# Softmax sums turned to columns by fp32 products and their inverses spread by TensorE, in a transformer layer on eight cores

## The edit

After the change, TensorE turns the sums of each pair into columns of A_PS with eight fp32 products against a cell of ones, VectorE inverts them there and splits each inverse into two bf16 parts, and TensorE spreads the parts over 64 partitions each with the identity (sixteen bf16 products into A_PS). VectorE divides from A_PS. The four transfers of sums and inverses of a pair go, with the HBM scratch, `dcol`, `dinv`, `rinv` and two of the four `un` buffers. The columns are made in the second slot after the pair's last, the spreading in the third (later for some pairs of chunks 1 and 3, as before, where the buffer is still read). Both steps join the order of A_PS's users (`a_mm`, `a_red`). The fill allows for them with 7.0 in one slot; the filler `rest` goes and `val` pieces move. VectorE may read a fill result before the second round of a slot. The last pair's steps stand in the tail, after 24 and 48 fill matmuls. Converted weights are waited for in groups of five instead of four.

```diff
-C_EPS, C_LNQ = 0, 1
+C_EPS, C_LNQ, C_SUM = 0, 1, 2
...
+    cells[63:65, C_SUM] = 1.0
...
-MAIN = (group("val", 2, range(5, 8)) + group("val", 3, range(5)) + group("wo", 0, range(8)) + norm2(0)
-        + group("val", 3, range(5, 8)) + [("rest", 0, 0)] + gate_up(0) + group("down", 0, range(6))
+MAIN = (group("val", 2, range(5, 8)) + group("val", 3, range(1)) + group("wo", 0, range(8))
+        + group("val", 3, range(1, 3)) + norm2(0) + group("val", 3, range(3, 8)) + gate_up(0) + group("down", 0, range(6))
...
+    if n in PAIR_END:
+
+        cost += 7.0
...
+PAIR_END = {slot_of_pair(G) + NK[G // 8] + 1 for G in range(8 * NCH - 1)}
...
-INVERT = {slot_of_pair(G) + NK[G // 8] + 4: G for G in range(8 * NCH - 1)}
...
 def divide_slot(G):
-    s = slot_of_pair(G) + NK[G // 8] + (11 if G < 7 else 9 if G == 7 else 12)
+    s = slot_of_pair(G) + NK[G // 8] + 2
     if G // 8 == 1:
         s = max(s, slot_end(("wo", 0, 7)) + 1)
+    elif G // 8 == 3:
+        s = max(s, slot_end(("wo", 1, 7)) + 1)
     return s
...
+SPREAD_AT = {divide_slot(G): G for G in range(8 * NCH - 1)}
+COLUMNS_AT = {divide_slot(G) - 1: G for G in range(8 * NCH - 1)}
...
 def un_buf(G):
-    return G % 4 if G < 8 else G % 2
+    return G % 2
...
-CGRP = 4
+CGRP = 5
...
-            def sums_to_columns(G):
-                b = G % 2
-                u = un[un_buf(G)]
-                e.wait_ge(un_ev, G + 1)
-                if G >= 2:
-                    e.wait_ge(den_inv, G - 1)
-                e.dma_start(out=dcol[b][:, 0:4], in_=u[64:65, 0:512]).then_inc(ld_dcol[b], 16)
-                e.dma_start(out=dcol[b][:, 4:8], in_=u[63:64, 512:1024]).then_inc(ld_dcol[b], 16)
-
-            def inverses_out(G):
...
-            def inverses_in(G):
...
+            def turn_sums(G, na):
+
+                u = un[un_buf(G)]
+                e.wait_ge(un_ev, G + 1)
+                e.wait_ge(a_red, na)
+                for j in range(4):
+                    e.matmul(A_PS[:, j:j + 1], u[64:65, j * 128:(j + 1) * 128], cells[64:65, C_SUM:C_SUM + 1],
+                             start=True, stop=True)
+                for j in range(4):
+                    mm = e.matmul(A_PS[:, 512 + j:513 + j], u[32:64, 512 + j * 128:512 + (j + 1) * 128],
+                                  cells[32:64, C_SUM:C_SUM + 1], start=True, stop=True)
+                mm.then_inc(a_mm, 1)
+
+            def spread_inverses(G, na):
+
+                e.wait_ge(d_split, G + 1)
+                e.wait_ge(a_red, na)
+                for hh in range(2):
+                    for j in range(4):
+                        to = A_PS[64 * hh:64 * hh + 64, hh * 512 + j * 128:hh * 512 + (j + 1) * 128]
+                        for part in range(2):
+                            x = part * 8 + hh * 4 + j
+                            mm = e.matmul(to, parts[:, x:x + 1].to_broadcast([128, 64]), ident,
+                                          start=(part == 0), stop=(part == 1))
+                mm.then_inc(a_mm, 1)
...
+                if n in COLUMNS_AT:
+                    turn_sums(COLUMNS_AT[n], na)
+                    na += 1
+                if n in SPREAD_AT:
+                    spread_inverses(SPREAD_AT[n], na)
+                    na += 1
+                for _ in range(middle(n), POS[n + 1]):
                     next(fill)
...
-            for _ in fill_units(TAIL):
+            fill = fill_units(TAIL)
+            for _ in range(24):
+                next(fill)
+            turn_sums(8 * NCH - 1, na)
+            for _ in range(24):
+                next(fill)
+            spread_inverses(8 * NCH - 1, na + 1)
+            for _ in fill:
                 pass
...
-            def invert_sums(G):
-                b = G % 2
-                e.wait_ge(ld_dcol[b], 32 * (G // 2 + 1))
-                if G >= 2:
-                    e.wait_ge(st_dinv[b], 16 * (G // 2))
-                e.reciprocal(dinv[b], dcol[b]).then_inc(den_inv, 1)
...
+            def invert_columns(G, na):
+                k = G
+                e.wait_ge(a_mm, na + 1)
+                e.reciprocal(pinv.rearrange("p (a j) -> p a j", a=2),
+                             A_PS.rearrange("p (a t) -> p a t", a=2)[:, :, 0:4]).then_inc(a_red, 1)
+                e.wait_ge(a_red, na + 1)
+                e.tensor_copy(parts[:, 0:8], pinv).then_inc(d_high, 1)
+                e.wait_ge(d_high, k + 1)
+                e.tensor_sub(parts[:, 8:16], pinv, parts[:, 0:8]).then_inc(d_split, 1)
...
+            def divide_spread(G, na):
+                c, p = G // 8, G % 8
+                to = attn_of(c)[p]
+                e.wait_ge(a_mm, na + 1)
+                wait_attn(c)
                 u = un[un_buf(G)]
-                e.tensor_mul(to[0:64, :], u[0:64, 0:512], rinv[b][0:64, :])
-                e.tensor_mul(to[64:128, :], u[64:128, 512:1024], rinv[b][64:128, :]).then_inc(nrm, 1)
+                e.tensor_mul(to[0:64, :], u[0:64, 0:512], A_PS[0:64, 0:512])
+                e.tensor_mul(to[64:128, :], u[64:128, 512:1024], A_PS[64:128, 512:1024]).then_inc(a_red, 1)
```

More of the change, by code:

```diff
@@ L133, in round_width @@
     return (qt + 1) * 128 if rd == G // 8 else 512
-MMS = {"val": 8, "wo": 8, "mean": 8, "sq": 8, "gate": 8, "up": 8, "down": 24, "rest": 14}
+MMS = {"val": 8, "wo": 8, "mean": 8, "sq": 8, "gate": 8, "up": 8, "down": 24}
 def group(kind, c, ms):
@@ L209, with middle, read_end @@
     READ_AT[slot_end(_key, LATE.get(_key[0], 0))].append(_key)
+def middle(n):
+    return POS[n] + (POS[n + 1] - POS[n]) // 2
+def read_end(key):
+    return END[key] + LATE.get(key[0], 0)
 RSTD_AT = {slot_end(("sq", c, 0)) + 1: c for c in range(3)}
@@ L218 @@
 assert all(slot_end(("gate", c, 0), -7) >= slot_end(("sq", c, 0)) + 6 for c in range(3))
-INVERT = {slot_of_pair(G) + NK[G // 8] + 4: G for G in range(8 * NCH - 1)}
 def divide_slot(G):
-    s = slot_of_pair(G) + NK[G // 8] + (11 if G < 7 else 9 if G == 7 else 12)
+    s = slot_of_pair(G) + NK[G // 8] + 2
     if G // 8 == 1:
         s = max(s, slot_end(("wo", 0, 7)) + 1)
-    return s
-DIVIDE = {divide_slot(G): G for G in range(8 * NCH - 1)}
-assert len(DIVIDE) == 8 * NCH - 1
-assert all(slot_end(("wo", c, 0)) >= divide_slot(8 * c + 7) for c in range(3))
+    elif G // 8 == 3:
+        s = max(s, slot_end(("wo", 1, 7)) + 1)
+    return s
+SPREAD_AT = {divide_slot(G): G for G in range(8 * NCH - 1)}
+COLUMNS_AT = {divide_slot(G) - 1: G for G in range(8 * NCH - 1)}
+assert all(slot_end(("wo", c, 0), -7) >= divide_slot(8 * c + 7) + 1 for c in range(3))
+SPREAD_NO = {}
+_at = N_PRO
+for _n in range(NSLOT):
+    _at += len(ROUND_AT[_n]) + (_n in COLUMNS_AT)
+    if _n in SPREAD_AT:
+        _at += 1
+        SPREAD_NO[SPREAD_AT[_n]] = _at
+SPREAD_NO[8 * NCH - 1] = _at + 2
+N_A = _at + 2
 def un_buf(G):
-    return G % 4 if G < 8 else G % 2
+    return G % 2
 def un_before(G):
     return max((g for g in range(G) if un_buf(g) == un_buf(G)), default=None)
-assert all(divide_slot(un_before(G)) < slot_of_pair(G) + NK[G // 8] for G in range(4, 8 * NCH))
+assert all(divide_slot(un_before(G)) < slot_of_pair(G) + NK[G // 8] for G in range(2, 8 * NCH))
 SMALL_AT = {}
@@ L252 @@
         SMALL_AT.setdefault(MAX_SLOT[_G] + 3, []).append(("rows", _G))
[L253 to L256, removed]
 assert all(MAX_SLOT[G] + 6 <= slot_of_pair(G) for G in range(3, 8 * NCH))
@@ L267 @@
 PRO_ROUNDS = [[]] * 8 + [[r] for r in range(4)] + [[4 + 2 * j, 5 + 2 * j] for j in range(4)]
-TURN = [6, 7, 2, 3, 0, 1, 4, 5]
+TURN = [6, 7, 0, 1, 2, 3, 4, 5]
 BANK_OF = {}
 _used = [0] * 8
-for _k, _key in enumerate(x for x in PRO + STAGE0 + MAIN if x[0] != "rest"):
+for _k, _key in enumerate(x for x in PRO + STAGE0 + MAIN):
     _b = 6 + _k % 2
@@ L349, in build @@
     wscr = nc.dram_tensor("wscr", [80, 128, 1024], BF16).ap()
-    rscr = nc.dram_tensor("rscr", [2, 2, 512], F32).ap()
     BASE = 16896
@@ L368, in build @@
     U = X + RING * 2048
-    rinv = [sb(f"rinv_{i}", [128, 512], F32, U + 8192 + i * 2048) for i in range(2)]
     AT = U + 12288
@@ L380, in build @@
     act_g = [sb(f"actg_{i}", [128, 512], F32, L + 4096 + i * 2048) for i in range(2)]
-    un = [sb(f"un_{i}", [128, 1024], F32, (U + i * 4096 if i < 2 else L + (i - 2) * 8192)) for i in range(4)]
+    un = [sb(f"un_{i}", [128, 1024], F32, U + i * 4096) for i in range(2)]
     rsq = [sb(f"rsq_{k}", [128, 512], BF16, L + k * 1024) for k in range(8)]
@@ L420, in build @@
     mrow = [sb(f"mrow_{i}", [128, 128], BF16, CO + 2368 + i * 256) for i in range(2)]
-    dcol = [sb(f"dcol_{i}", [128, 8], F32, CO + 2880 + i * 32) for i in range(2)]
-    dinv = [sb(f"dinv_{i}", [128, 8], F32, CO + 2944 + i * 32) for i in range(2)]
+    pinv = sb("pinv", [128, 8], F32, U + 10240)
+    parts = sb("parts", [128, 16], BF16, U + 10272)
     ident = sb("ident_sb", [128, 128], BF16, CO + 3008)
@@ L454, in build @@
     ld_qrow = [sem(f"ld_qrow{i}") for i in range(4)]
-    ld_dcol = [sem(f"ld_dcol{i}") for i in range(2)]
-    st_dinv = [sem(f"st_dinv{i}") for i in range(2)]
```

(81 more changed lines are left out.)

## The computation

```python
_d["L0_attn_x"] = jax.random.normal(..., (8, 2048, 1024), dtype=_x0.dtype)

def _L0_attn_ref(x, Wq1, Wk1, Wq2, Wk2, Wv, Wo, bo):
    ...
    A1 = jnp.einsum('bnhr,bmhr->bhnm', q1, k1)
    A2 = jnp.einsum('bnhr,bmhr->bhnm', q2, k2)
    logits = A1 * A2 * SCALE
    causal = jnp.triu(jnp.ones((n, n), dtype=bool), 1)
    logits = jnp.where(causal[None, None], -jnp.inf, logits)
    attn = jax.nn.softmax(logits, axis=-1)
    out = jnp.einsum('bhnm,bmhd->bnhd', attn, v).reshape(b, n, c)
    return out @ Wo.T + bo

def _L0_ffn_ref(x, w_gate, w_up, w_down):
    ...
    h = jax.nn.silu(gate) * up          # hidden width 3072
    return jnp.einsum('bsh,dh->bsd', h, wd)

x = x + _L0_attn_ref(_layernorm(x, axis=-1), ...)
x = x + _L0_ffn_ref(_layernorm(x, axis=-1), ...)
```

## The kernel as it stood

| | |
|---|---|
| time before | 1172.07 us, median of 2 runs (1168.24 to 1175.9) |
| profiled execution | 1176.68 us; span of its slowest core 1175.1 us |
| spans of the eight cores | 1124.5 to 1175.1 us |
| granted TensorE clock of the eight cores | 0.962 to 0.986 of full speed |
| TensorE busy | 1036.2 us (88%) |
| VectorE busy | 591.5 us (50%) |
| ScalarE busy | 516.9 us (44%) |
| chain of waits that ended last | TensorE 61%, DMA 16%, VectorE 7%, issue 6%, sync queue 4% |

### Profiler output for the unedited kernel

The page is one execution under the profiler, slowest core; times in us unless marked ns, Lnnn a source line. Parts: engine busy times, 40 slices in busy tenths (PEclk is TensorE's granted clock), DMA queues, the critical chain, the costliest instruction groups (busy, mean ns, idle before and its releaser), DMA issues.

```text
span 1175.1 us, 20000 instructions; the slowest of 8 cores (1124.5 to 1175.1 us)
## 1 busy us (share of the span) xinstructions
PE 1036.2 (88%) x6112; PEld 426.0 (36%) x6112; DVE 591.5 (50%) x744; ACT 516.9 (44%) x676; POOL 243.8 (21%) x282
## 2 busy tenths in 40 slices
PE   3697765876798899998999999999999999899998
PEld 1343322332333333333333333333333334344443
DVE  4455455465755455567765565567655411351211
ACT  2553433533454455345555555345555563133310
POOL 5440100002332222001222211003122220043320
PEclk9899888988899899999999999999999999899999
DMA  7978569856587886453443433551433344655553
GB/s 195 235 124 140 69 86 156 143 77 106 83 156 142 140 146 144 128 162 83 110 108 86 137 92 90 145 155 54 145 91 91 93 117 123 183 146 151 153 170 116
DMA packets 96089, 148.96 MB, mean 127 GB/s; under 512 B 34154, under 2 KB 38762, under 8 KB 94442
## 3 DMA queue, kind: packets, MB, share of 16 engines
q10 hardware_dynamic: 48640, 86.01, 26.6%
q0 software_dynamic: 3280, 23.86, 16.0%
q1 hardware_dynamic: 44068, 37.81, 13.5%
HBM read 157.52 MB, written 29.49 MB: 159 GB/s over the span
## 4 chain that ended last, share of the span: by engine, by line
PE 61%; DMA 16%; DVE 7%; issue 6%; SPq 4%; ACT 3%; POOL 2%; ACTq 1%; DVEq 0%; POOLq 0%
PE ps L866 37%; PE ps L858 10%; PE ps L842 6%; DMA dcol<-un 5%; PE ps L825 4%; DMA rscr<-dinv 3%; DMA mrow<-mneg 3%; DMA xt<-xr 3%; DVE mpart L1138 3%; ACT Pt L1043 2%; PE ps L800 1%; DVE xn L1196 1%; SPq L584 1%; PE ps L770 1%; POOL cen L715 1%
## 5 line engine op out<-in xcount | busy, mean ns | idle before, releaser
L1138 DVE TENSOR_REDUCE mpart<-ps 128x2 f32<-128x1024 f32 (+2 forms) x320 | 340.5, 1064 | 229.2 <-PE ps L825 141.7
L1043 ACT ACTIVATE Pt<-ps 128x1024 bf16<-128x1024 f32 (+1 forms) x320 | 286.4, 895 | 235.1 <-PE ps L812 116.7
L866 PE MATMUL ps<-xn,ring 128*128 128x512 bf16 x1536 | 366.5, 382 | 4.9 <-DVE actg L1217 3.8
L866 PEld LDWEIGHTS ps<-xn,ring 128*128 128x128 bf16 x1536 | 149.5, 99 | 185.5 <-issue 18.4
L720 POOL TENSOR_TENSOR h<-actg,upc 128x512 bf16<-128x512 f32 x96 | 121.7, 1268 | 378.4 <-ACT upc L1083 373.0
L858 PE MATMUL ps<-Pt,VO 128*128 128x512 bf16 (+3 forms) x640 | 178.7, 362 | 0.9 <-DVE actg L1217 0.4
L866 PE MATMUL ps<-h,ring 128*128 128x512 bf16 x768 | 177.3, 379 | 0.0
L825 PE MATMUL ps<-K,Q 33*128 33x512 bf16 (+3 forms) x640 | 115.6, 354 | 68.1 <-DVE mpart L1138 67.7
L842 PE MATMUL ps<-Q,K 33*128 33x512 bf16 (+3 forms) x640 | 115.8, 357 | 25.1 <-ACT Pt L1043 22.0
L1217 DVE SCALAR_TENSOR_TENSOR actg<-th,ps 128x512 f32<-128x512 f32 x96 | 66.0, 687 | 136.7 <-ACT th L1076 134.8
L866 PEld LDWEIGHTS ps<-h,ring 128*128 128x128 bf16 x768 | 74.5, 98 | 87.4 <-issue 1.4
(11 more groups left out here) (63 smaller groups left out, 562.1 us busy)
## 6 DMA issues: line engine op xcount, KB each, us to landing
ring<-wscr ACTq DMA_DIRECT2D x320, 256.0 KB, 3.4
xt<-xr SPq DMA_DIRECT2D x16, 512.0 KB, 8.6
rinv<-rscr SPq DMA_DIRECT2D x64, 128.0 KB, 4.6
resid<-xT SPq DMA_DIRECT2D x32, 256.0 KB, 5.1
out<-resid SPq DMA_DIRECT2D x32, 256.0 KB, 3.2
wscr<-wgT POOLq DMA_DIRECT2D x24, 256.0 KB, 7.3
wscr<-wuT POOLq DMA_DIRECT2D x24, 256.0 KB, 6.8
wscr<-wdT POOLq DMA_DIRECT2D x24, 256.0 KB, 6.9
```

Source lines behind the costliest of these rows:

```text
L866: mm = e.matmul(fb, ring[t % RING][:, k * 128:(k + 1) * 128], rhs[k], start=(first and k == 0), stop=(last and k == 7))
L1043: e.activation(Pt[n % 2].rearrange("p (a t) -> p a t", a=2)[:, :, off:512], S_PS.rearrange("p (a t) -> p a t", a=2)[:, :, off:512], AF.Exp ...
L1138: e.reduce_max(mpart[G % 2].rearrange("p (a x) -> p a x", a=2)[:, :, qt * 4 + rd:qt * 4 + rd + 1], A_PS.rearrange("p (a t) -> p a t", a=2) ...
```

## On the chip

Run time went up by 10.5%.

The changed kernel takes 1299.79 us (median of 12 runs) against 1176.0 us (10 runs) of the kernel before; the ratio is 1.105, 95% interval 1.101 to 1.109. In some executions the cores of one die show a lower clock than the other's and the time is longer (up to 1455.34 us for the changed kernel); the two medians count these, all ratios and the times given for the kernel with bf16 products leave them out. The forecast was 1161 us, with a range that ended at 1196.

What follows compares the result with a forecast made beforehand. From 118 to 330 us the chain through small sync-queue transfers and a low TensorE clock bind; from 330 us TensorE itself. 1172 - 55 + 50, and some 6 us less for the maxima's queue: 1161 us, 8 in 10 between 1128 and 1196.

Steps and rivals of the forecast that it cites:

- 8 us of gain from the clock: From 118 to 330 us, the clock recovers from 0.84 towards 0.98, saving some 8 us.
- the balanced fill would absorb a little of the new work: Beyond early idle time, which takes about a third of 32 us, balanced fill absorbs little more of TensorE's 62 us.
- two microseconds a pair are 62 us on TensorE, of which 50 are paid: Added TensorE products: 0.8 us turning and 1.2 us spreading per pair, 62 us in all, 50 us paid.
- the two extra users of the shared buffer cost about as much as VectorE's other lost waits give: Two extra users per pair of the shared PSUM buffer, about offset by VectorE's other lost waits; no net time.
- the removed transfers give 55 us, and 6 more for the queue: Four transfers per pair removed: 42 us VectorE waits, 8 clock, 5 tail; some 6 more from the maxima's freed queue.
- the 42 us from VectorE's waits: In the early stretch, VectorE's waits for sums and spread inverses go, saving 42 us.
- The rival that I named: Each fp32 product costs 0.3 us, 3.7 us a pair, fully paid from 330 us: about 1205 us; slower by over 2%, 0.20.

## Looking back

### Why the prediction was wrong

**The main cause: the changed kernel leaves TensorE idle just ahead of narrow products, and its clock falls nearly each time.** TensorE works through slots, and in each slot "fill" matmuls of the other layers stand between the steps of the attention; a cost for each slot decides how many. The change adds an allowance of seven fill matmuls (7.0, about 1.5 us) to the slot in which the sums are turned, and that empties it of fill in 28 of 31 cases. So TensorE waits, mostly 1.48 us, for VectorE's reduction of the maxima, and then runs eight fp32 products of one column each, 1.45 us at full clock. With this the granted clock falls to 0.50 (1.2 GHz), before the products have ended in most cases, and stays there for 3 to 4 us or for about 7 us. Among the last 21 pairs that happened with 18 of the 19 that have such a wait, and with neither of the two that have none, though their products were the same. With the slot's fill kept and put ahead of the products, and all of the products still there, the kernel took 1217.6 us instead of 1299.8: 82 us less (by the ratios, 1.021 and 1.105 to the kernel before, the difference is nearer 99). In the two profiled executions TensorE's busy time for the same 7136 matmuls fell by 55.7 us (1175.2 to 1119.5; the mean clock rose from 0.916 to 0.968) and its idle time by 29 us. The prediction had no term for this: it counted 8 us of gain from the clock and said that the balanced fill would absorb a little of the new work. But the allowance stood in the diff, and it could have been asked how many fill matmuls that slot keeps (none) and what then hides the 1.23 us reduction that the products must wait for (nothing).

**What brings the clock down is the whole thin stretch, not the products alone.** With bf16 products of 0.23 us behind the same wait, the clock still fell with 14 of the 19 pairs, but not for as long, and the kernel took 1232.5 us. With two of the eight fp32 products it was 13 pairs and 1236.4 us (one run). With all fp32 products and the wait covered by fill it was 2 pairs of 21, with 0.65 and 0.34 us of wait left. In the changed kernel the clock had fallen in three pairs 0.3 to 1.0 us before the first product, so the wait and what stands ahead of it can be enough; the products lengthen the stretch. The Trainium skill, "TensorE: Matmul & The Clock Gate", section "Part 1: The HAM clock gate", says that activity releases the throttle and that the rate is either full or half. The traces agree: over four microseconds in which TensorE was busy throughout the clock was 0.50, in the next four it returned to full, and stretches that do not cross a change show 1.00 or 0.50.

**The step "two microseconds a pair are 62 us on TensorE, of which 50 are paid": the size was too low and the discount wrong.** At full clock the eight fp32 products measured 1.45 us (I took 0.8) and the sixteen spreading products 0.81 us (I took 1.2): 2.26 us for a pair, 72 us for 32 pairs. I had priced both from four masking products that take 0.31 us together, as 0.08 us each; but one of those lasts 0.19 us by itself and they overlap, so a quarter of the four is too high a price for one of sixteen: a spreading product took 0.05 us in its row, a bf16 turning product 0.03. Hardly anything was absorbed by idle time. From the kernel without the transfers and with nothing in their place to the one with the new steps and the fill ahead, TensorE's busy time rose by 89.8 us (1029.7 to 1119.5) and its idle time fell by 3.0 (96.7 to 93.7). Of the 89.8 us the new products took 79 as they ran, some of them at half clock; the other 10 lie in the other matmuls, at a mean clock of 0.968 instead of 0.973. Replacing fp32 by bf16 in the kernel with the fill ahead gave 41 us (1217.6 to 1176.6), where 32 times 1.22 us is 39. The Trainium skill, "FP8 and Floating Point Precision", section "TensorE Precision Notes", gives true fp32 four passes through the array. In the trace each fp32 product is two matmul instructions, and the group took six times as long as the bf16 one (1.45 against 0.23 us); the number of passes inside is not visible.

**The step "the two extra users of the shared buffer cost about as much as VectorE's other lost waits give": it holds for TensorE's idle time over the run, not for the early stretch.** With the fill ahead and bf16 products TensorE waits 12.0 us for divisions, 10.1 for reductions ahead of the spreading and 7.1 ahead of the turning, 29 us in sum, which are new. But other waits are shorter: for the exponentials 3.2 us, where the kernel without transfers and with nothing in their place has 21.2, and ahead of the maxima's own scores 15.9 us, where it has 27.5. The whole idle time is 98.7 us against 96.7. From the first to the eleventh pair it is 9 us more, and TensorE is busy 21 us longer there, so the eleventh pair's result is copied at 294 us, as in the kernel before, and at 265 us without the new steps.

**The step "the removed transfers give 55 us, and 6 more for the queue": right in mechanism, some 10 us too large.** With the transfers and the inversion left out and nothing in their place, the kernel took 1129.4 us, 0.958 of the kernel before (0.951 to 0.965), about 50 us less. TensorE's wait for reductions fell from 67.7 to 27.5 us, its whole idle time by 42 us (138.9 to 96.7), its busy time by 6.5. I had taken the 42 us from VectorE's waits, which need not be TensorE's; that the two agree is in part luck. The clock came back less than I took: 0.84 to 0.85 between 118 and 242 us, 0.88 to 0.94 up to 330 us.

**The sum as measured**, in spans of the profiled executions: 1175.1 us before; 48.7 less without the transfers; 86.8 more with the new steps in place and the fill ahead of them; 84.8 more with the slot emptied: 1298.0. I had taken 61 less, 50 more and nothing. What I missed made more than half of the loss. The rival that I named, 0.3 us for each fp32 product and 1205 us, had the right sign. Without the empty slot it would have been near, at 1217.6 us, but with some luck: it put 3.7 us on a pair, where 2.26 was measured (0.18 for an fp32 product).

### What to carry to other kernels

When work is added to a stream that is filled by a cost model, count what the model takes out of that very slot, and ask what then covers the wait in front of the new work: here an allowance of 1.5 us turned into 1.5 us of idle TensorE. A short idle stretch is priced with what it does to the clock: 36 us of waits (43.2 less 7.3) came with 56 us of slower matmuls. To turn a row to columns, bf16 products took a sixth of the time of fp32 ones (0.23 against 1.45 us for eight), if the values may be cut to bf16. And before taking a transfer off one chain, compare its worth (50 us) with what the substitute adds to the engine that is the bound (72 us at full clock).

### What the runs showed of the hardware that I had not expected

- An idle stretch of 1.48 us in an otherwise busy TensorE, with products one column wide behind it, went with a fall to half the clock for 3 to 7 us (18 of 19 pairs with waits of 0.95 to 2.51 us, one of them for 10 us); the same products without the idle stretch left it at 1.00.
- An fp32 product with 128 weight columns and one moving column took 0.18 us in a row of eight, its bf16 counterpart 0.03 us; the fp32 one was issued as two matmul instructions with two weight loads of 0.19 us each, overlapping.
- Sixteen bf16 products of 128 columns with one column of inverses repeated 64 times as weights took 0.81 us, 0.05 us each, about a quarter of the 0.21 us of a fill matmul with 512 columns: the repeated column showed no price of its own.
